# Eight cores, eight layers: a wait among the weight loads, channel sums moved to GpSimd, bf16 signs, merged values, a hidden layer in two pieces

## The chip, the cores and the metric

The kernel runs on the 8 cores of one Trainium2 chip. Every core works on its own two sequences (called streams 0 and 1) of 128 tokens by 256 channels, with its own copy of all weights; the cores exchange nothing. The metric is the device time in microseconds (us) of the slowest of the eight cores. Engines: PE (TensorE) multiplies matrices, DVE (VectorE), ACT (ScalarE) and POOL (GpSimd) do the rest, SP (SyncE) issues nearly all transfers.

## The reference, cut to what matters

`x` has 16 x 128 x 256 values. Eight residual steps follow each other, each on a layer norm of `x`:

```python
x = x + L0_xattn(ln(x), ctx)      # relu(feat @ W_fc.T + b_fc) for x and ctx, 16 heads of 16, + b_v
x = x + L0_ffn(ln(x))             # pick one of 8 experts per token: gates, argmax, low-rank update
x = x + L1_xattn(ln(x), ctx)      # latent attention, 16 heads: kv_c = ctx @ W_kvc, windowed mask
x = x + L1_ffn(ln(x))             # causal attention (k, q, v from latents, RoPE), then 8 experts, top 2 of 7
x = x + L2_xattn(ln(x), ctx)      # one head over ctx
x = x + L2_ffn(ln(x))             # x @ (sign(w) * mean|w|).T + bias
x = x + L3_xattn(ln(x), ctx)      # 32 heads of 8 in 8 groups: v = ctx @ w_v.T, out @ w_o.T + b_o
x = x + L3_ffn(ln(x))             # relu(x @ tern(w_fc).T) ** 2 @ tern(w_proj).T, hidden width 640
```

`tern(w)` is +1, 0 or -1 times the mean of `|w|`. The layer norm's subtraction of the mean is folded into the weights: from each weight matrix its mean over the 256 input channels is taken away ("centred"), so that PE may multiply `x` itself.

## The kernel before, in words

The whole program is written by hand as steps. A step has a name: the layer (`0`, `0f`, `1`, `1f`, `2`, `2f`, `3`, `3f`, where `f` is the second half of a layer), what it does, the stream, and sometimes a group of heads. `prep` steps prepare weights and belong to no stream. One list of steps per engine (`PE_ORDER`, `DVE_ORDER`, `ACT_ORDER`, `POOL_ORDER`) is the order in which that engine issues its work; an engine never passes a step of its own list. Between engines there are only semaphores. PE writes into PSUM through two rings: two large banks for "score" jobs and four small ones for all others; a job takes the next bank of its ring, and PE waits until the job that had it before has been read out.

Steps that matter here, with their lines:

- SP issues in program order (L413 on): `x` of stream 0 (L415), the first weight `fc`, the context `cxT` of stream 0 (L419), the weights of keys and queries (L417), `x` of stream 1 (L420), and then everything else, 14 MB in all.
- `0 ref`, `0 sup` and `0 k` on PE (helper line L1137) need `fc`, then the key weight. On DVE, `0 ask 1` (L763 on) needs `x` of stream 1 and stands before `0 k 0` (L921), whose result the first scores need.
- `prep c in`, `prep c q`, `prep c fc` and `ctx mean` find means over 256 channels: PE multiplies both halves of a weight by a matrix of ones (L1190), and DVE subtracts (L788).
- `masks` on POOL (L507 to L514) builds the masks of one stream, `1 p` (L538) divides latent attention rows, `1f s` (L530) subtracts peaks.
- `1f rows` is the PE step that makes keys, queries and values of layer 1f from the latents (L1511, L1145, L1513); `3 v` makes the values of layer 3 (L1145), `1 kv` the latent values of layer 1.
- `1f gu` (L1145, into `score_psum`, with `wm`) is the first product of the experts, `1f gate` (L1074, L1077) uses it up on DVE, `1f route` (L1055 to L1064) computes the expert weights on DVE.
- `WARM` names steps before which PE multiplies ones by ones (L1154) while it would wait.

The four lists decide all of it: which engine waits for which follows from where a step stands. This is how a mean is taken, and how a step asks for another's result:

```python
for b in range(n):
    ins = T.matmul(bank[:, at:at + wide], ones[:, :], w[:, b * cols + at:b * cols + at + wide], start=(b == 0), stop=(b == n - 1))
...
elif name == "ctx mean":
    pe.wait_ge(cxT_loaded[s], 16)
    mean_of((name, s), cxT[s][:, :])
```

## Time and profile before

| | us |
|---|---|
| median of 3 runs | 187.1 (186.96 to 205.88) |
| the profiled execution | 188.11 |
| its span, slowest core (core 6) | 186.2 |
| spans of the eight cores | 181.8 to 186.2 |

The profile's page, busy time of each engine and the 40 slices of the span (4.66 us each):

```profile
PE 171.3 (92%) x1284; PEld 129.7 (70%) x1284; DVE 121.4 (65%) x544; ACT 91.2 (49%) x229; POOL 63.3 (34%) x96
...
PE   7399799999799999999988999999998989999894
PEclk9759999999999999999999999999999999999999
DMA  5999999969930000000000000000000000000001
```

A digit is the busy share of a slice in tenths (9: 90% or more), in the PEclk row the granted clock of TensorE in tenths of full speed, in the DMA row the mean busy share of the core's 16 DMA engines.
### The profile page before, as it was taken

Reading aid. Unit: us, or ns where it says so; the run is one execution under the profiler, and the core shown is the slowest. Engines: PE = TensorE matmul, PEld = TensorE weight load, DVE = VectorE, ACT = ScalarE, POOL = GpSimd, SP = SyncE. Lnnn points to the kernel's source line nnn. Section 1 sums busy time; section 2 is a strip of 40 time slices with the busy share of each in tenths; the row PEclk is TensorE's granted clock in tenths of the full one; section 3 lists DMA queues with packets and bytes.
Section 4 is the critical chain, followed back from the end, with each engine's and each line's share of the span. In section 5 each row is a group of like instructions: output and inputs, shape, how many; then the busy total and the mean of one; then the engine's idle time right before and its main releaser. Section 6 shows DMA issues by size and latency. Waiting matters only on the chain.

```text
span 186.2 us, 3808 instructions; the slowest of 8 cores (181.8 to 186.2 us)
## 1 busy us (share of the span) xinstructions
PE 171.3 (92%) x1284; PEld 129.7 (70%) x1284; DVE 121.4 (65%) x544; ACT 91.2 (49%) x229; POOL 63.3 (34%) x96
## 2 busy tenths in 40 slices
PE   7399799999799999999988999999998989999894
PEld 7398779867366879594766775455876657696893
DVE  1015829888999999971396726648727697773531
ACT  3023687847454399867234652323315264774230
POOL 4011400216529217090081722200013399882200
PEclk9759999999999999999999999999999999999999
DMA  5999999969930000000000000000000000000001
GB/s 74 260 219 322 222 322 310 308 217 360 328 126 2 0 5 0 0 0 4 0 0 0 5 2 4 0 0 0 0 0 4 2 0 4 0 2 4 0 4 56
DMA packets 5891, 14.73 MB, mean 79 GB/s; under 512 B 2288, under 2 KB 4080, under 8 KB 5360
## 3 DMA queue, kind: packets, MB, share of 16 engines
q1 hardware_dynamic: 5728, 14.41, 26.5%
q8 instruction: 11, 0.18, 0.4%
q10 hardware_dynamic: 144, 0.07, 0.1%
q14 instruction: 8, 0.07, 0.1%
HBM read 14.22 MB, written 0.26 MB: 78 GB/s over the span
## 4 chain that ended last, share of the span: by engine, by line
PE 68%; DVE 17%; POOL 4%; DMA 4%; issue 3%; ACT 2%; SPq 0%; DVEq 0%
PE general_psum L1130 13%; PE score_psum L1145 8%; PE general_psum L1145 7%; PE general_psum L1137 6%; POOL prob_rows L530 4%; PE score_psum L1329 4%; PE general_psum L1496 4%; DMA w<-in_w 4%; PE general_psum L1561 4%; PE general_psum L1416 3%; DVE prob_rows L816 2%; PE general_psum L1389 2%; PE score_psum L1137 2%; PE score_psum L1357 2%; PE score_psum L1179 2%
## 5 line engine op out<-in xcount | busy, mean ns | idle before, releaser
L476 POOL TENSOR_TENSOR rstd<-var_eps,minus_half 128x1 f32<-128x1 f32 (+1 forms) x18 | 10.5, 587 | 72.4 <-DVE var_eps L768 72.3
L1130 PE MATMUL general_psum<-const,prob_rows 128*128 128x128 f32 x194 | 27.0, 277 | 1.5 <-POOL prob_rows L530 1.0
L530 POOL TENSOR_TENSOR prob_rows<-prob_rows,peak 128x512 f32<-128x512 f32 x24 | 24.2, 1040 | 7.3 <-DVE peak L816 7.3
L1130 PEld LDWEIGHTS general_psum<-const,prob_rows 128*128 128x128 f32 x194 | 21.5, 141 | 6.7 <-POOL prob_rows L530 4.2
L816 DVE CUSTOM_DVE_ANT_0 prob_rows<-score_psum,mask 128x128 f32<-128x128 f32 x96 | 20.9, 286 | 2.9 <-PE score_psum L1357 2.6
L655 ACT ACTIVATE probs<-general_psum 128x512 f32<-128x512 f32 x28 | 15.6, 599 | 7.4 <-PE general_psum L1130 6.9
L1145 PE MATMUL score_psum<-wm,zT 128*128 128x512 f32 x32 | 14.4, 592 | 0.0
L562 ACT ACTIVATE big<-general_psum 128x512 f32<-128x512 f32 x16 | 9.2, 594 | 9.0 <-PE general_psum L1130 8.2
L562 ACT ACTIVATE zT<-general_psum 128x256 f32<-128x256 f32 x16 | 6.1, 383 | 13.3 <-PE general_psum L1130 13.1
L538 POOL TENSOR_TENSOR prob_rows<-prob_rows,inverse 128x512 f32<-128x512 f32 x8 | 8.1, 1041 | 13.1 <-DVE inverse L939 13.1
L639 ACT ACTIVATE prob_rows<-prob_rows,peak 128x128 f32<-128x128 f32 x34 | 10.6, 391 | 2.4 <-DVE peak L816 2.4
L816 DVE DVE_READ_ACCUMULATOR2_ANT peak<- 128x1 f32 x130 | 10.8, 83 | 0.0
L1145 PEld LDWEIGHTS score_psum<-wm,zT 128*128 128x128 f32 x32 | 5.8, 190 | 5.8 <-issue 5.7
L1416 PE MATMUL general_psum<-probs,values 128*32 128x128 f32 x256 | 9.0, 276 | 0.1
L653 ACT ACTIVATE probs<-general_psum 128x512 f32<-128x512 f32 (+1 forms) x14 | 7.0, 548 | 2.3 <-PE general_psum L1130 2.2
L1416 PEld LDWEIGHTS general_psum<-probs,values 128*32 128x32 f32 x256 | 7.0, 109 | 1.6 <-issue 1.0
L816 DVE CUSTOM_DVE_ANT_0 prob_rows<-score_psum,causal 128x128 f32<-128x128 f32 x32 | 6.9, 285 | 1.7 <-PE score_psum L1179 1.7
L1329 PE MATMUL score_psum<-kcT,big 128*128 128x128 f32 x64 | 8.0, 278 | 0.0
L1329 PEld LDWEIGHTS score_psum<-kcT,big 128*128 128x128 f32 x64 | 7.5, 192 | 0.6 <-issue 0.6
L1477 PE MATMUL score_psum<-w_query,qcT 96*128 96x512 f32 x16 | 7.7, 604 | 0.0
L1496 PE MATMUL general_psum<-w_out,big 128*128 128x256 f32 x32 | 7.6, 386 | 0.0
L1154 PE MATMUL general_psum<-ones 128*128 128x128 f32 x32 | 6.6, 368 | 1.0 <-POOL ones L462 1.0
(260 smaller groups left out, 373.8 us busy)
## 6 DMA issues: line engine op xcount, KB each, us to landing
wm<-in_wm SPq DMA_DIRECT2D x1, 3072.0 KB, 29.9
w1o<-in_w1o SPq DMA_DIRECT2D x1, 2560.0 KB, 15.4
w1q<-in_w1q SPq DMA_DIRECT2D x1, 1280.0 KB, 11.6
w3f<-in_w3f SPq DMA_DIRECT2D x1, 1280.0 KB, 19.5
w1f<-in_w1f SPq DMA_DIRECT2D x1, 842.0 KB, 19.2
w<-in_w SPq DMA_DIRECT2D x1, 832.0 KB, 21.2
w<-in_w SPq DMA_DIRECT2D x3, 256.0 KB, 7.2
w_query<-in_qr SPq DMA_DIRECT2D x1, 384.0 KB, 15.0
```

Source lines behind the costliest of these rows:

```text
L476: G.tensor_tensor(rstd[s][:, 0:n], var_eps[s][:, 0:n], minus_half[:, 0:n], ALU.pow).then_inc(power_out[s], 1)
L530: G.tensor_tensor(part, part, spread(top[:, a * 4:a * 4 + 4], P), ALU.subtract).then_inc(rows_lowered[s], 1)
L562: S.activation(out, source(bank), ACT.Copy).then_inc(emptied(*job), 1)
L639: ins = S.activation(rows_p[:, own], rows_p[:, own], ACT.Exp, scale=-1.0, bias=top[:, i:i + 1])
L655: S.activation(probs_of(s, layer, g, a)[:, 0:n], bank[:, 0:n], ACT.Exp, scale=-1.0).then_inc(emptied(*job), 1)
L816: ins = V.tensor_tensor_reduce(out=out[:, own], in0=bank[:, own], in1=mask[:, :], scale=scale, scalar=worst, op0=ALU.add, op1=ALU.min, acc ...
L1130: ins = T.transpose(bank[:, b * P:b * P + P], source[:, b * P:b * P + P], ident)
L1137: ins = T.matmul(bank[:, m * P:m * P + P], w[:, b * cols + m * P:b * cols + m * P + P], actT[:, b * P:b * P + P], start=(b == 0), stop=(b ...
L1145: ins = T.matmul(out, actT[:, b * P:b * P + P], w[:, b * cols + at:b * cols + at + wide], start=(b == 0), stop=(b == n - 1))
L1329: ins = T.matmul(bank[:, i * P:(i + 1) * P], big[s][:, h * P:h * P + P], kcT[s][:, :], start=True, stop=True)
L1416: ins = T.matmul(bank[SLOT * row:SLOT * (row + 1), at * P:(at + 1) * P], values[s][:, v * SLOT:(v + 1) * SLOT], held[:, i * P:i * P + P], ...
L1496: ins = T.matmul(bank[:, 0:WIDTH], big[s][:, at:at + P], w_out[:, pair * WIDTH:(pair + 1) * WIDTH], start=(pair == 0), stop=(pair == H1 // ...
```

## The change

- SP issues `x` of stream 0, `fc` and `cxT` of stream 0, then waits until `fc` has landed, and only then issues the rest, in the same order.
- `prep c in`, `prep c q` and `ctx mean` (twice): POOL adds the two halves of the weight (128x256, 128x256, 128x128), and PE multiplies the sum by ones once instead of two halves.
- `prep c fc`: the ternary signs of `w_fc` are also written in bf16, and PE multiplies these by bf16 ones.
- `3 v` is gone (twice): `1 kv` multiplies by both value weights at once and ACT copies both results. The transfers of `w1`, `w1f` and `w3` change in size (128x320 to 128x448, 128x1684 to 128x1428, 128x1664 to 128x1536).
- `1f rows`: the zero blocks are gone; products with 64 rows of the latents each, at rows 64 to 127 and 0 to 63.
- `3f h` and `3f out`: the hidden width of 640 is handed on as 384 and 256, with ReLU and square of the first part on their own.
- `1f route` is split in two steps, keys of layer 3 and some sums get other places in memory, and PE multiplies ones before two more steps.
- All four lists are reordered. On SP nothing changes but the wait.

The reordering at two places. The first is POOL, from the last power before the masks of stream 0 to `1 p`. Before:

```order
L476 TENSOR_TENSOR rstd<-var_eps,minus_half 128x1
L507 CAST seg_f<-seg_i 128x1
L508 TENSOR_SCALAR seg_lo<-seg_f 128x1
L509 TENSOR_SCALAR above<-const,seg_f 128x128
L510 TENSOR_SCALAR mask<-keep_i 128x128
L511 TENSOR_SCALAR mask<-pad_i 128x128
L512 TENSOR_SCALAR below<-const,seg_lo 128x128
L513 TENSOR_TENSOR mask<-mask,causal 128x128
L514 TENSOR_TENSOR mask<-above,below 128x128
L538 TENSOR_TENSOR prob_rows<-prob_rows,inverse 128x512 x8
```

And now (L520 is the sum of `prep c in`, L530 that of `ctx mean 1`, L525 that of `prep c q`):

```order
L495 TENSOR_TENSOR rstd<-var_eps,minus_half 128x1
L542 CAST seg_f<-seg_i 128x1
L543 TENSOR_SCALAR seg_lo<-seg_f 128x1
L544 TENSOR_SCALAR above<-const,seg_f 128x128
L545 TENSOR_SCALAR mask<-keep_i 128x128
L546 TENSOR_SCALAR mask<-pad_i 128x128
L547 TENSOR_SCALAR below<-const,seg_lo 128x128
L548 TENSOR_TENSOR mask<-mask,causal 128x128
L549 TENSOR_TENSOR above<-above,below 128x128
L520 TENSOR_TENSOR w<-w1f 128x256
L530 TENSOR_TENSOR w<-cxT 128x128
L525 TENSOR_TENSOR w<-w 128x256
```

Three sums now stand between the masks and `1 p`, and the one that PE needs for `ctx mean 1` comes behind the masks and behind another sum. The second place is PE in layer 1f, behind `1f rows 1`. Before (L1190 is `prep c fc`, L1130 with `big` `1f qk 1`, L1179 `1f s 1`, L1416 `1f av 0`, the last row `3 v 0`):

```order
L1190 MATMUL score_psum<-w3f,ones 128x512 x2
L1190 MATMUL score_psum<-w3f,ones 128x128 x2
L1130 MATMUL general_psum<-const,big 128x128 x4
L1130 MATMUL general_psum<-const,prob_rows 128x128 x8
L1179 MATMUL score_psum<-big,tB 128x256 x8
L1130 MATMUL general_psum<-const,prob_rows 128x128 x8
L1416 MATMUL general_psum<-probs,values 32x128 x16
L1130 MATMUL general_psum<-const,prob_rows 128x128 x8
L1130 MATMUL general_psum<-const,narrow_out 128x128 x4
L1145 MATMUL general_psum<-w,cxT 128x64 x2
```

And now (L1471 is `1f av 0`, L1230 `1f s 1`, L1241 `prep c fc`):

```order
L1181 MATMUL general_psum<-const,prob_rows 128x128 x16
L1181 MATMUL general_psum<-const,big 128x128 x4
L1471 MATMUL general_psum<-probs,values 32x128 x16
L1230 MATMUL score_psum<-big,tB 128x256 x8
L1181 MATMUL general_psum<-const,narrow_out 128x128 x4
L1241 MATMUL score_psum<-signs,ones_signs 128x512 x2
L1241 MATMUL score_psum<-signs,ones_signs 128x128 x2
L1181 MATMUL general_psum<-const,big 128x128 x2
L1181 MATMUL general_psum<-const,prob_rows 128x128 x8
```

The transposes of stream 0's rows and its `1f av` stand before `1f s 1`, `prep c fc` behind it, and `3 v` is gone.

The diff, cut to its core:

```diff
-W1_NAMES = [("kvc", KB * KVC), ("dq", KB * QC)]
+W1_NAMES = [("kvcv", KB * 2 * KVC), ("dq", KB * QC)]
...
-W3_NAMES = [("q", KB * WIDTH), ("k", KB * WIDTH), ("v", KB * G3 * HD3), ("o", KB * WIDTH)]
+W3_NAMES = [("q", KB * WIDTH), ("k", KB * WIDTH), ("o", KB * WIDTH)]
...
-    ('prep c fc',), ('1f qk', 1), ('1f t', 0, 0), ('1f s', 1), ('1f t', 0, 1), ('1f av', 0, 0), ('1f t', 1, 0),
...
+    ('1f t', 0, 0), ('1f t', 0, 1), ('1f qk', 1), ('1f av', 0, 0), ('1f s', 1), ('1f ao', 0, 0), ('prep c fc',),
+    ('1f o', 0), ('1f t', 1, 0), ('1f out', 0), ('1f t', 1, 1), ('1f h', 0), ('1f av', 1, 0), ('1f router', 0),
+    ('1f ao', 1, 0), ('1f gu', 0, 0), ('1f o', 1), ('1f out', 1), ('1f gu', 0, 1), ('1f h', 1), ('1f m', 0, 0),
...
+    ('0 ask', 0), ('0 ask', 1), ('0 z', 1), ('0 z', 0), ('0 ref rows', 0), ('prep sel',), ('0f ask', 0),
+    ('0 ref rows', 1), ('1 ask', 0), ('0f ask', 1), ('ctx mean', 0), ('masks', 1), ('1 ask', 1), ('masks', 0),
+    ('prep c in',), ('ctx mean', 1), ('prep c q',), ('1 p', 0, 0), ('1 p', 0, 1), ('1 p', 1, 0), ('1 p', 1, 1),
...
+WARM = {('0 zT', 0): 9, ('0 ref', 0): 1, ('0 k', 0): 3, ('1 zT', 0): 2, ('0f onehot', 1): 2, ('1f out', 1): 1,
+        ('2 s', 1, 0): 1, ('3 s', 0, 0): 2, ('3 s', 1, 0): 2, ('3f zT', 1): 1}
...
+        w2f = W0["fc"]
...
+        values3 = [W0["q"][:, s * G3 * SLOT:(s + 1) * G3 * SLOT] for s in range(STREAMS)]
+        keys3 = [w1q[:, s * KB * HPG * P:(s + 1) * KB * HPG * P] for s in range(STREAMS)]
+        signs, ones_signs = sb("signs", KB * FF3, BF16), sb("ones_signs", P, BF16)
...
+        in_sum, q_sum = W0["k"][:, 0:WIDTH], W0["k"][:, WIDTH:2 * WIDTH]
+        ctx_sum = [W0["v"][:, s * P:(s + 1) * P] for s in range(STREAMS)]
...
             sp.dma_start(x_in[0][:, :], A["x"][0]).then_inc(x_loaded[0], 16)
-            for name, at in (("fc", AT_FC), ("k0", AT_K), ("q0", AT_Q)):
+            sp.dma_start(w0[:, AT_FC], A["w0"][:, AT_FC]).then_inc(loaded["fc"], 16)
+            sp.dma_start(cxT[0][:, :], A["ctxT"][0]).then_inc(cxT_loaded[0], 16)
+            sp.wait_ge(loaded["fc"], 16)
+            for name, at in (("k0", AT_K), ("q0", AT_Q)):
                 sp.dma_start(w0[:, at], A["w0"][:, at]).then_inc(loaded[name], 16)
-                if name == "fc":
-                    sp.dma_start(cxT[0][:, :], A["ctxT"][0]).then_inc(cxT_loaded[0], 16)
             sp.dma_start(x_in[1][:, :], A["x"][1]).then_inc(x_loaded[1], 16)
             sp.dma_start(cxT[1][:, :], A["ctxT"][1]).then_inc(cxT_loaded[1], 16)
...
+                elif name == "prep c in":
+                    for t in range(STREAMS):
+                        moved(pool, "0 k", t)
+                    pool.wait_ge(in_scaled, 1)
+                    first = W1F["first"]
+                    G.tensor_tensor(in_sum, first[:, 0:WIDTH], first[:, WIDTH:2 * WIDTH], ALU.add).then_inc(in_added, 1)
+                elif name == "prep c q":
+                    for t in range(STREAMS):
+                        moved(pool, "0 k", t)
+                    pool.wait_ge(loaded["w3"], 16)
+                    G.tensor_tensor(q_sum, W3["q"][:, 0:WIDTH], W3["q"][:, WIDTH:2 * WIDTH], ALU.add).then_inc(q_added, 1)
+                elif name == "ctx mean":
+                    for t in range(STREAMS):
+                        moved(pool, "0 v", t)
+                    pool.wait_ge(cxT_loaded[s], 16)
+                    G.tensor_tensor(ctx_sum[s], cxT[s][:, 0:P], cxT[s][:, P:2 * P], ALU.add).then_inc(ctx_added[s], 1)
...
-                    copy_out((name, s), values1[s][:, 0:KVC], lambda bank: bank[:, 0:KVC])
+                    bank = filled(act, name, s)
+                    S.activation(heads(values3[s][:, :], G3)[:, :, HD0], ones[:, 0:G3], ACT.Copy)
+                    S.activation(heads(values3[s][:, :], G3)[:, :, 0:HD3], heads(bank[:, KVC:2 * KVC], G3), ACT.Copy)
+                    S.activation(values1[s][:, :], bank[:, 0:KVC], ACT.Copy).then_inc(emptied(name, s), 1)
...
+                    cut = FIRST_HIDDEN * P
+                    act.wait_ge(first_hidden[s], 1)
+                    S.activation(big[s][:, 0:cut], bank_of((name, s))[:, 0:cut], ACT.Relu).then_inc(relu_first[s], 1)
                     bank = filled(act, name, s)
-                    S.activation(big[s][:, 0:FF3], bank[:, 0:FF3], ACT.Relu).then_inc(emptied(name, s), 1)
+                    S.activation(big[s][:, cut:FF3], bank[:, 512:512 + FF3 - cut], ACT.Relu).then_inc(emptied(name, s), 1)
...
+                    target = (signs[:, :], w)[i]
                     vec.wait_ge(loaded["w3f"], 16)
                     filled(vec, "prep query")
                     now(V.tensor_scalar(tmp, w, ternary[:, 4 + i:5 + i], None, ALU.is_lt))
-                    V.scalar_tensor_tensor(out=w, in0=w, scalar=ternary[:, 2 + i:3 + i], in1=tmp, op0=ALU.is_gt, op1=ALU.subtract).then_inc(w3f_ready, 1)
+                    V.scalar_tensor_tensor(out=target, in0=w, scalar=ternary[:, 2 + i:3 + i], in1=tmp, op0=ALU.is_gt, op1=ALU.subtract).then_inc(w3f_ready, 1)
...
+                    if of[1] == 0:
+                        vec.wait_ge(router_exp[s], 1)
+                        now(V.tensor_scalar(cell(s, 1), cell(s, 1), 1.0, None, ALU.add))
+                        now(V.reciprocal(cell(s, 1), cell(s, 1)))
+                        take(s, cell(s, 1, N), lone[s][:, 3:4], cell(s, 3, N))
+                        now(V.scalar_tensor_tensor(out=cell(s, 4, N), in0=cell(s, 3, N), scalar=-2.0, in1=cell(s, 1, N), op0=ALU.mult, op1=ALU.add))
+                        continue
...
+                    cut = FIRST_HIDDEN * P
+                    vec.wait_ge(relu_first[s], 1)
+                    V.tensor_tensor(big[s][:, 1024:1024 + cut], big[s][:, 0:cut], big[s][:, 0:cut], ALU.mult).then_inc(relu_squared[s], 1)
                     moved(vec, name, s)
-                    V.tensor_tensor(big[s][:, 1024:1024 + FF3], big[s][:, 0:FF3], big[s][:, 0:FF3], ALU.mult).then_inc(relu_squared[s], 1)
+                    V.tensor_tensor(big[s][:, 1024 + cut:1024 + FF3], big[s][:, cut:FF3], big[s][:, cut:FF3], ALU.mult).then_inc(relu_squared[s], 1)
...
-            def mean_of(job, w, n=KB):
+            def mean_of(job, w, n=KB, lhs=ones):
 
                 bank = free_bank(*job)
                 cols = w.shape[1] // n
                 for at in range(0, cols, 512):
                     wide = min(512, cols - at)
                     for b in range(n):
-                        ins = T.matmul(bank[:, at:at + wide], ones[:, :], w[:, b * cols + at:b * cols + at + wide], start=(b == 0), stop=(b == n - 1))
...
-                    pe.wait_ge(in_scaled, 1)
-                    mean_of((name,), W1F["first"])
+                    pe.wait_ge(in_added, 1)
+                    mean_of((name,), in_sum, 1)
                 elif name == "prep c q":
-                    pe.wait_ge(loaded["w3"], 16)
-                    mean_of((name,), W3["q"])
+                    pe.wait_ge(q_added, 1)
+                    mean_of((name,), q_sum, 1)
                 elif name == "prep c fc":
                     pe.wait_ge(w3f_ready, 1)
-                    mean_of((name,), W3F["fc"])
+                    pe.wait_ge(memsets_done, 1)
+                    mean_of((name,), signs[:, :], lhs=ones_signs)
                 elif name == "ctx mean":
-                    pe.wait_ge(cxT_loaded[s], 16)
-                    mean_of((name, s), cxT[s][:, :])
+                    pe.wait_ge(ctx_added[s], 1)
+                    mean_of((name, s), ctx_sum[s], 1)
                 elif name == "prep sums":
...
-                    T.matmul(bank[:, 0:3 * P], qcT[s][:, :], W1F["up"][:, 0:3 * P], start=True, stop=True)
-                    rows_out(bank[:, 3 * P:4 * P], zT[s], W1F["first"], 2 * P, at=P)
-                    done(T.matmul(bank[:, 512:512 + WIDTH], qcT[s][:, :], W1F["up"][:, 3 * P:3 * P + WIDTH], start=True, stop=True), name, s)
+                    T.matmul(bank[:, 0:2 * P], qcT[s][LATENT:P, :], W1F["up"][LATENT:P, 0:2 * P], start=True, stop=True)
+                    T.matmul(bank[:, 512:512 + P], qcT[s][0:LATENT, :], W1F["up"][0:LATENT, 0:P], start=True, stop=True)
+                    T.matmul(bank[:, 512 + 2 * P:1024], qcT[s][0:LATENT, :], W1F["up"][0:LATENT, P:P + WIDTH], start=True, stop=True)
+                    done(rows_out(bank[:, 512 + P:512 + 2 * P], zT[s], W1F["first"], 2 * P, at=P), name, s)
...
-                    done(blocks_out(bank, W3F["fc"], FF3, zT[s], FB3), name, s)
+                    for m in range(FB3):
+                        for b in range(KB):
+                            ins = T.matmul(bank[:, hidden_at(m):hidden_at(m) + P], W3F["fc"][:, b * FF3 + m * P:b * FF3 + m * P + P], zT[s][:, b * P:b * P + P],
+                                           start=(b == 0), stop=(b == KB - 1))
+                        if m == FIRST_HIDDEN - 1:
+                            ins.then_inc(first_hidden[s], 1)
+                    done(ins, name, s)
...
-                    done(rows_out(bank[:, 0:WIDTH], big[s][:, 1024:1024 + FF3], W3F["proj"], WIDTH, FB3), name, s)
+                    for b in range(FB3):
+                        if b == FIRST_HIDDEN:
+                            pe.wait_ge(relu_squared[s], 2)
+                        ins = T.matmul(bank[:, 0:WIDTH], big[s][:, 1024 + b * P:1024 + b * P + P], W3F["proj"][:, b * WIDTH:(b + 1) * WIDTH],
+                                       start=(b == 0), stop=(b == FB3 - 1))
+                    done(ins, name, s)
```

## Rows read from the trace of the kernel before

**Rows 1.** Spans of the cores: core, us, mean granted TensorE clock.

```profile
core 1: 181.8 us, clock 1.000
...
core 6: 186.2 us, clock 0.982
```

**Rows 2.** Timeline, PE of core 6: start, us, engine, line, [idle <-releaser].

```profile
8.38 2.04 PE L1137 MATMUL general_psum<-zT,w 128*128 128x128 f32 x8 [2.10 <-DMA w<-in_w]
```

**Rows 3.** Timeline, PE of core 1.

```profile
6.29 1.16 PE L1137 MATMUL general_psum<-zT,w 128*128 128x128 f32 x8 [0.32 <-ACT zT L562]
```

**Rows 4.** Timeline, DVE of core 6, start.

```profile
10.39 0.43 DVE L763 BATCH_NORM_STATS2 stats<-x_in 128x6 f32<-128x256 f32 x1 [4.82 <-DMA x_in<-in_x]
...
14.76 1.37 DVE L921 TENSOR_SCALAR big<-general_psum,w,const 128x128 f32<-128x128 f32 x4 [3.54 <-PE general_psum L1137]
```

**Rows 5.** Timeline, DVE of core 1, start.

```profile
8.35 0.43 DVE L763 BATCH_NORM_STATS2 stats<-x_in 128x6 f32<-128x256 f32 x1 [3.09 <-DMA x_in<-in_x]
...
10.31 1.37 DVE L921 TENSOR_SCALAR big<-general_psum,w,const 128x128 f32<-128x128 f32 x4 [1.13 <-PE general_psum L1137]
```

**Rows 6.** DMA issues of core 6: count, KB, us to landing.

```profile
w<-in_w SPq DMA_DIRECT2D x1, 259.0 KB, 7.1
```

**Rows 7.** DMA issues of core 3.

```profile
w<-in_w SPq DMA_DIRECT2D x1, 259.0 KB, 3.3
```

**Rows 8.** Stretches of core 6: busy us, granted clock, DMA share, GB/s.

```profile
4.00:5.00 1.00, 0.67 (x6) 0.47 (x5) 0.34 (x3) 0.00 (x0) 0.44 (x1) 1.00 0.82 72
8.00:9.00 1.00, 0.62 (x3) 0.65 (x4) 0.00 (x0) 0.00 (x0) 0.00 (x0) 0.50 1.07 397
```

**Rows 9.** Timeline, SP of core 6: `x` of stream 1 is issued.

```profile
3.06 0.43 SPq L420 DMA_DIRECT2D x_in<-in_x  x1
```

**Rows 10.** Timeline, POOL of core 6: masks 1, then masks 0.

```profile
47.75 0.75 POOL L512 TENSOR_SCALAR below<-const,seg_lo 128x128 f32<-128x128 f32 x1
...
58.87 1.94 POOL L512 TENSOR_SCALAR below<-const,seg_lo 128x128 f32<-128x128 f32 x1
...
61.30 0.45 POOL L514 TENSOR_TENSOR mask<-above,below 128x128 f32<-128x128 f32 x1
...
111.42 0.73 POOL L542 TENSOR_TENSOR x<-x,tA 128x256 f32<-128x256 f32 x1 [3.62 <-DVE tA L1031]
```

**Rows 11.** Timeline, DVE of core 6, layer 1.

```profile
57.14 0.69 DVE L788 SCALAR_TENSOR_TENSOR w1f<-general_psum,w1f 128x512 f32<-128x512 f32 x1
...
58.66 1.55 DVE L868 SCALAR_TENSOR_TENSOR w3f<-w3f,ternary,w1q 128x1280 f32<-128x1280 f32 x1
...
64.46 0.28 DVE L816 CUSTOM_DVE_ANT_0 prob_rows<-score_psum,mask 128x128 f32<-128x128 f32 x1
```

**Rows 12.** Timeline, PE of core 6: `ctx mean 1`, `1 s 0 0`.

```profile
61.57 0.61 PE L1190 MATMUL general_psum<-cxT,ones 128*128 128x128 f32 x4
62.01 1.95 PE L1329 MATMUL score_psum<-kcT,big 128*128 128x128 f32 x16
```

**Rows 13.** Timeline, PE of core 6, from latents to experts.

```profile
86.25 0.60 PE L1513 MATMUL score_psum<-w1f,qcT 128*128 128x256 f32 x2
...
95.19 0.88 PE L1511 MATMUL score_psum<-w1f,qcT 128*128 128x384 f32 x2 [0.49 <-DVE peak L816]
...
96.88 2.40 PE L1190 MATMUL score_psum<-w3f,ones 128*128 128x512 f32 x8
...
125.56 0.55 PE L1145 MATMUL general_psum<-w,cxT 128*128 128x64 f32 x4
...
133.72 0.60 PE L1130 MATMUL general_psum<-const,big 128*128 128x128 f32 x4
```

**Rows 14.** Busy us, a stretch of core 6: PE, PEld, DVE, ACT, POOL.

```profile
123.50:132.70 9.20, 9.20 (x38) 5.76 (x37) 8.30 (x31) 2.69 (x6) 0.00 (x0) 1.00 0.00 0
```

**Rows 15.** Timeline, DVE of core 6, the last `1f gate`.

```profile
131.58 1.12 DVE L1077 SCALAR_TENSOR_TENSOR big<-prob_rows,expert_w,score_psum 128x128 f32<-128x128 f32 x4
```

**Rows 16.** Timeline, PE of core 6, the end: `3f out 1`.

```profile
179.11 4.48 PE L1145 MATMUL general_psum<-w3f,big 128*128 128x256 f32 x20
```

79 lines of the change are left out of this document (40 added, 39 removed), and 98 rows, old and new, of tables (ACT_ORDER, DVE_ORDER, PE_ORDER, POOL_ORDER).

## The prediction

> **What bounds the kernel now.** I read the cores' spans first. The slowest, core 6, takes 186.2 us, core 1 only 181.8 [rows 1]. Next the timelines of both from the front, to find where they part. DVE's `0 k` starts at 14.76 on core 6 and at 10.31 on core 1 [rows 4, 5]; from there to the end it is 171.4 on the one and 171.5 on the other. So the whole difference between cores is made in the first 15 us, and the rest is one fixed program. What core 6 waits for there: PE begins with `fc` at 8.38 after a wait of 2.10 for that transfer, where on core 1 it begins at 6.29 and waits for ACT alone [rows 2, 3]; and `x` of stream 1 reaches DVE at 10.39 instead of 8.35 [rows 4, 5]. The same transfer of 259 KB takes 7.1 us on core 6 and 3.3 on core 3 [rows 6, 7]. The transfer engines look full (share 0.82 to 1.07), but move 72 GB/s in one microsecond and 397 in another; the granted clock is 0.50 in the later one, the 1.2 GHz level, while PE is 0.62 busy [rows 8].
>
> The rest is bound by PE in the plain sense: in the page's 40 slices it is at 9 nearly everywhere, and in the stretch of the second experts it has no idle time at all, 9.20 of 9.20, while DVE has 8.30 [rows 14]. DVE is close behind, so what is taken from PE counts only until DVE is late. All sums below are for core 6 and made against the profiled execution, 188.11, which is 1.9 more than its span. That execution stands 1.0 above the median of 187.1.
>
> **The wait on SP.** Now `fc` shares the transfer engines with `x` and the context of stream 0 only. I take its landing at core 1's time, about 6.3. The key and query weights and `x` of stream 1, issued until now by 3.06 plus 0.43 [rows 9], are issued behind it, each 0.43: `x` of stream 1 starts at about 7.3 instead of 3.06. At 397 GB/s [rows 8] the two weights (some 256 KB each) and `x` (128 KB) need 1.6 us, and I add 2 for the way from issue to the first bytes, as an estimate: `x` is there at 10.9. `0 k` on core 1 starts 1.96 after `x` came with 1.13 of it idle [rows 5], so `0 k` can start 0.8 after `x`, at 11.7. That is 3.0 sooner than 14.76. Bounds: not sooner than core 1 did, 10.31, a gain of 4.4; and if `x` takes from issue to use the 7.3 us that it took before (3.06 to 10.39 [rows 4, 9]), `0 k` starts at 15.4, a loss of 0.6. I take **-3.0** (range -4.4 to +0.6). Queued behind the wait stand all later transfers, moved some 4 us; the 2.10 for `fc` [rows 2] is core 6's only wait of PE for a transfer, first to last, so I price them at nothing.
>
> **Means by POOL.** The sum of `ctx mean 1` stands behind `masks 0`, whose last row ends at 61.30 + 0.45 = 61.75, and behind the sum of `prep c in`. A POOL operation on 128x256 took 0.73, one on two 128x128 inputs 0.45 [rows 10]. The sum is ready at 61.75 + 0.73 + 0.45 = 62.93. PE comes to `ctx mean 1` at 61.57 [rows 12]: a wait of 1.36. Behind it on PE stands `1 s 0 0`, which ends at 62.01 + 1.95 = 63.96, and DVE takes it at 64.46 [rows 11, 12]: 0.5 is slack. **+0.9**, range 0 (POOL gets to its masks early, since nothing but its own list holds them) to +2.1. The upper end is from L512, which took 1.94 on POOL while DVE ran its 1.55 us operation on `w3f` and 0.75 without it [rows 10, 11]: another such collision costs 1.2. The Trainium skill says why ("SBUF — State Buffer", SBUF: two separate sides: VectorE and GpSimd hold their shared port pair as an exclusive lock, a VectorE operation with two SBUF inputs against a GpSimd one that reads SBUF); the row agrees, and by that rule every sum moved to POOL may be stopped for the length of a DVE subtraction, which makes the sum here 2.1 rather than 0.9.
>
> The halved products save 0.3 (half of 0.61 [rows 12]) for each `ctx mean`, about twice that for `prep c in` and `prep c q`. I price them at nothing, since in layer 1 PE now stands behind POOL and DVE; 0.3 to 1.5 of gain is the other end. `prep c in` on DVE, 0.69 [rows 11], moves from before a wait to behind `1 s 0 1`, into DVE's row of score work: **+0.3**, range 0 to 0.7. The two new `WARM` products are each half of a row of 0.61 [rows 12] and stand where PE waits: nothing, 0.3 each if it doesn't.
>
> **Less for PE in layers 1f to 3.** `prep c fc` is 2.40 in 8 instructions [rows 13]; in bf16 there are 4, so 1.2 less if they keep their length (0 to 2.1 less otherwise). `1f rows`: the 256 columns' row of 0.60 [rows 13] can run beside the others, since it now uses the other 64 rows: 0.6 less for each stream. `3 v`, 0.55 [rows 13], goes twice. Together 1.2 + 1.2 + 1.1 = 3.5. Off it goes the second `1f rows`, 0.6, before which PE waits 0.49 for DVE [rows 13]: nothing gained by being early there. And 1.0 more: the last `1f gate` ends on DVE at 131.58 + 1.12 = 132.70, PE takes its result at 133.72 [rows 13, 15], and DVE is 8.30 of 9.20 busy on the way [rows 14], so that much is all PE can advance against DVE before it waits, while two of the savings fall in or just before that stretch. **-1.9**, range -3.0 to -0.5. `1f route` in two steps moves no work.
>
> **The end.** `3f out 1` begins at 179.11 straight behind `3f h 1` [rows 16], with no wait, so handing the hidden layer on in two pieces can only add operations on ACT and DVE beside PE: **0**.
>
> **Sum.** -3.0 + 0.9 + 0.3 - 1.9 = -3.7, and 188.11 - 3.7 = **184.4 us**. Against the median of 187.1 this is -1.4%: the 1.0 by which the profiled execution stands higher comes from the slow start of its slowest core, which the wait takes away on whichever core has it, so I keep 184.4 as the forecast for the median too. A measurement can tell 2% here: below 183.4 is faster, above 190.8 slower.
>
> **Rivals.**
>
> *POOL in time.* `masks 0` depends on nothing of this stage; a POOL that starts it sooner hides the sums. For it: POOL is busy a third of the time. Against: one list, and layer 1's powers before it. Time 188.11 - 3.0 + 0.3 - 1.9 = 183.5.
>
> *PE counts in full.* The 9.20 of 9.20 [rows 14] says that each microsecond off PE is one off the end. Then the last term is -3.0, the time 183.3, with POOL in time 182.4. Against: DVE's slack of 1.0.
>
> *The wait brings nothing.* `fc` was first but one in the queue already; what was issued behind it may never have stood in its way, so it lands as late as before, on core 6 at 8.38. Against: it took 3.3 on one core and 7.1 on another [rows 6, 7], so something else than its size makes the time. The first term becomes -0.9 to 0, the time 186.5 to 187.4. The Trainium skill ("DMA: Bandwidth & Descriptors", Queues, rings and completion order) has each transfer engine take the descriptors of one queue in ring order, which is this rival's mechanism; no row here separates the engines.
>
> *Slower: the transfers behind the wait come late.* `fc` lands at 8.38 all the same, the three transfers are issued by 9.7 and take 7.1 [rows 6]; `x` is there at 16.8, `0 k` starts at 17.6 to 18.2 with PE at 0.50 of its clock [rows 8], 2.8 to 3.4 late. 188.11 + 3.4 + 0.9 + 0.3 - 1.9 = 190.8. It decides from a start of `0 k` at 18.2 on. Against: less is in flight than before, so transfers should be shorter.
>
> **Chances.** Forecast 0.42 (its own range 183.2 to 186.2), POOL in time 0.20, PE in full 0.13, wait brings nothing 0.20, slower 0.05. Below 183.4 lie all of PE in full, half of POOL in time, and a quarter of the forecast's own spread: 0.35. Above 190.8: 0.05. Between: 0.60. The range 182.0 to 187.2 holds the first three and most of the fourth.
>
> **What would show it.** In the changed kernel's trace: spans of the eight cores within 2 us of each other, `0 k` on DVE at 11 to 13 on all; `fc` of 3.5 to 5.2 us from issue to landing; a wait of PE for POOL's sum of about 1.4 at `ctx mean 1`, and DVE late at `1 s 0 0` by half of it or more; `prep c fc` at 1.2 or less; no idle time of PE between the hidden layer and the end. The forecast falls if `fc` takes 7 again on any core, if `0 k` starts after 14, or if PE has new waits for DVE of over 1.5 in the experts.

## The result: 190.97 us, slower than before, and the profile after

Four executions of the changed kernel took 189.94, 190.91, 191.03 and 193.62 us, median 190.97; the kernel before 186.96 to 188.18 beside them (and 205.88 once), median 187.64. The ratio is 1.0153, with a 95% interval of 1.0102 to 1.0204: 1 to 2% slower. Ratios, here and below, leave out the executions that ran in a slower state (here 193.62 and 205.88); medians hold them. The forecast was 184.4 with a range to 187.2.

The profiled execution took 189.94. The cores' spans, core by core (they answer to [rows 1]):

```profile
core 0: 187.5 us, clock 0.991
core 1: 182.6 us, clock 1.000
core 2: 183.2 us, clock 1.000
core 3: 186.7 us, clock 0.991
core 4: 186.6 us, clock 1.000
core 5: 187.7 us, clock 0.991
core 6: 188.0 us, clock 1.000
core 7: 186.3 us, clock 0.991
```

The forecast had them level, within 2 us of each other. They are further apart than before (182.6 to 188.0, where it was 181.8 to 186.2), and every core is later than it was. The page, busy time and slices:

```profile
PE 165.9 (88%) x1274; PEld 124.8 (66%) x1274; DVE 121.3 (65%) x546; ACT 91.6 (49%) x233; POOL 65.6 (35%) x101
...
PE   7629799899889699999988699999998989999894
```

PE is 5.4 us less busy than before (171.3) on a core that is 1.8 us later. So the work was taken away as described, and more than its worth went into waiting. Core 6 was the slowest in both profiled executions, so its timeline can be cut at the same five steps in both:

| core 6, us | before | after | difference |
|---|---|---|---|
| start to `0 k` on DVE | 14.76 | 15.24 | +0.48 |
| `0 k` to `1 s 0 0` on PE | 47.25 | 49.39 | +2.14 |
| `1 s 0 0` to `1f rows 0` | 23.05 | 23.16 | +0.11 |
| `1f rows 0` to the first `1f moe` | 44.76 | 43.81 | -0.95 |
| from there to the end | 56.38 | 56.40 | +0.02 |

The five add up to 1.8, the whole difference of the spans. The first two are where the time went; the fourth is half of what was forecast.

**The start.** PE of core 6 (start, us, engine, line, what was made from what, idle time before and its releaser):

```profile
7.26 1.13 PE L1188 MATMUL general_psum<-zT,w 128*128 128x128 f32 x8 [1.18 <-DMA w<-in_w]
...
13.48 1.13 PE L1188 MATMUL general_psum<-tB,w 128*128 128x128 f32 x8 [3.52 <-DMA w<-in_w]
```

The first row answers to [rows 2]: `fc` is there at 7.26 instead of 8.38, 1.1 sooner. The second is new. PE has multiplied all that `fc` and the context allow, and stands 3.52 us before the key weight, which SP issued only after `fc` had landed. On five of the eight cores PE has this wait, of 0.44 to 3.52; before, no core had it. But the key weight was not the last to come. SP and DVE of core 6 (answering to [rows 9, 4]):

```profile
7.99 0.43 SPq L438 DMA_DIRECT2D x_in<-in_x  x1
```
```profile
14.44 0.43 DVE L804 BATCH_NORM_STATS2 stats<-x_in 128x6 f32<-128x256 f32 x1 [9.07 <-DMA x_in<-in_x]
14.90 0.18 DVE L805 BATCH_NORM_AGGREGATE mean_var<-stats 128x2 f32<-128x6 f32 x1
15.12 0.15 DVE L809 TENSOR_SCALAR var_eps<-mean_var 128x1 f32<-128x1 f32 x1
15.24 1.37 DVE L963 TENSOR_SCALAR big<-general_psum,w,const 128x128 f32<-128x128 f32 x4
```

`x` of stream 1, issued behind the two weights, is there at 14.44, 1.0 after the key weight, and DVE goes from its statistics straight to `0 k` at 15.24, with no idle time between. So it is on cores 1, 3, 4, 5 and 6. On cores 0, 2 and 7 DVE waits another 0.24 to 0.43 for PE's product. In the kernel before DVE had `x` at 10.39 on core 6 and stood 3.54 us for PE [rows 4].

**Layer 1.** POOL of core 6 between the masks of stream 1 and the sum that PE needs (rows answering to [rows 10]):

```profile
49.26 0.18 POOL L542 CAST seg_f<-seg_i 128x1 f32<-128x1 int32 x1 [3.45 <-DMA pad_i<-in_pad]
...
57.64 1.25 POOL L545 TENSOR_SCALAR mask<-keep_i 128x128 f32<-128x128 uint8 x1
58.96 1.89 POOL L546 TENSOR_SCALAR mask<-pad_i 128x128 f32<-128x128 int32 x1
...
62.18 0.97 POOL L549 TENSOR_TENSOR above<-above,below 128x128 f32<-128x128 f32 x1
63.12 0.72 POOL L520 TENSOR_TENSOR w<-w1f 128x256 f32<-128x256 f32 x1
63.80 0.46 POOL L530 TENSOR_TENSOR w<-cxT 128x128 f32<-128x128 f32 x1
```

and PE of cores 6, 1 and 7 at `ctx mean 1`, with `1 s 0 0` behind it:

```profile
64.31 0.49 PE L1241 MATMUL general_psum<-w,ones 128*128 128x128 f32 x2 [1.72 <-POOL w L530]
...
58.89 0.49 PE L1241 MATMUL general_psum<-w,ones 128*128 128x128 f32 x2 [1.72 <-POOL w L530]
59.22 1.95 PE L1384 MATMUL score_psum<-kcT,big 128*128 128x128 f32 x16
...
61.00 0.49 PE L1241 MATMUL general_psum<-w,ones 128*128 128x128 f32 x2 [1.71 <-POOL w L530]
61.32 3.31 PE L1384 MATMUL score_psum<-kcT,big 128*128 128x128 f32 x16
```

The wait is 1.71 or 1.72 on all eight cores. It is not the late `pad_i` (3.45 on core 6, none of which reaches PE, since POOL then stands for DVE before the masks of stream 0), but the order of POOL's list. On core 7 the sixteen products behind the wait take 3.3 us where core 1 needs 1.95. The same four microseconds behind the wait, of cores 7 and 1 (us, busy time of PE, PEld, DVE, ACT, POOL, granted clock, DMA share, GB/s):

```profile
61.30:65.30 4.00, 4.00 (x24) 4.00 (x23) 1.47 (x7) 0.00 (x0) 0.33 (x1) 0.57 0.01 4
...
59.20:63.20 4.00, 4.00 (x38) 4.00 (x37) 2.83 (x19) 1.56 (x5) 0.32 (x1) 1.00 0.02 4
```

After 1.71 us without work the granted clock of core 7 is at 1.2 GHz for most of the stretch (0.57 is the mean), that of core 1 stays at 2.4. Cores 5 and 7 come to `1f rows 0` 24.80 after `1 s 0 0`, the six others 23.14 to 23.16: 1.65 lost on top of the wait.

**Layer 1f.** Stretches from `1f rows 0` to the first `1f moe`, core 6 before and after:

```profile
85.06:129.82 44.76, 42.91 (x272) 27.71 (x271) 27.32 (x136) 18.58 (x46) 11.35 (x13) 1.00 0.00 1
...
87.79:131.60 43.81, 39.49 (x265) 25.20 (x264) 27.08 (x136) 17.77 (x43) 11.30 (x13) 1.00 0.00 1
```

The numbers behind the comma are busy times, PE's first. PE works 3.42 us less and is idle for 4.32 instead of 1.85, so 2.47 of the 3.42 came back as waiting. The largest new wait is at `prep c fc` (core 1):

```profile
101.76 0.70 PE L1241 MATMUL score_psum<-signs,ones_signs 128*128 128x512 bf16 x4 [1.37 <-DVE peak L857]
```

### The profile page after: what moved, and what is told of

It is laid out like the page before. It is cut to its first block, busy times and chain, and to the rows that moved or that the text cites. A ratio compares the mean times of both kernels' runs of the same rounds, so it can differ in the third digit from the quotient of the medians.

```text
span 188.0 us, 3803 instructions; the slowest of 8 cores (182.6 to 188.0 us)
## 1 busy us (share of the span) xinstructions
PE 165.9 (88%) x1274; PEld 124.8 (66%) x1274; DVE 121.3 (65%) x546; ACT 91.6 (49%) x233; POOL 65.6 (35%) x101
## 4 chain that ended last, share of the span: by engine, by line
PE 40%; DVE 15%; DMA 14%; POOL 12%; SPq 11%; issue 4%; ACT 2%; POOLq 0%; DVEq 0%
DMA pad_i<-in_pad 11%; PE general_psum L1181 8%; DVE prob_rows L857 6%; PE score_psum L1196 6%; SPq L448 6%; PE general_psum L1617 4%; POOL prob_rows L565 3%; DMA w<-in_w 3%; PE general_psum L1471 3%; PE score_psum L1645 2%; PE score_psum L1412 2%; PE general_psum L1658 2%; PE general_psum L1196 2%; POOL prob_rows L573 2%; PE general_psum L1551 2%
## 5 line engine op out<-in xcount | busy, mean ns | idle before, releaser
L690 ACT ACTIVATE probs<-general_psum 128x512 f32<-128x512 f32 x28 | 15.4, 597 | 4.6 <-PE general_psum L1181 4.3
L857 DVE CUSTOM_DVE_ANT_0 prob_rows<-score_psum,mask 128x128 f32<-128x128 f32 x64 | 13.8, 287 | 2.8 <-PE score_psum L1412 2.6
L857 DVE DVE_READ_ACCUMULATOR2_ANT peak<- 128x1 f32 x130 | 10.9, 84 | 0.0
L804 DVE BATCH_NORM_STATS2 stats<-x_in 128x6 f32<-128x256 f32 x2 | 0.9, 428 | 12.5 <-DMA x_in<-in_x 12.5
L1205 PE MATMUL general_psum<-ones 128*128 128x128 f32 x38 | 7.3, 345 | 1.0 <-POOL ones L480 1.0
L857 DVE CUSTOM_DVE_ANT_0 prob_rows<-score_psum,above 128x128 f32<-128x128 f32 x32 | 7.1, 287 | 1.7 <-PE score_psum L1384 1.7
L1205 PEld LDWEIGHTS general_psum<-ones 128*128 128x128 f32 x38 | 6.8, 257 | 1.6 <-POOL ones L480 1.0
```

What stands on the lines that cost most here:

```text
L690: S.activation(probs_of(s, layer, g, a)[:, 0:n], bank[:, 0:n], ACT.Exp, scale=-1.0).then_inc(emptied(*job), 1)
L857: ins = V.tensor_tensor_reduce(out=out[:, own], in0=bank[:, own], in1=mask[:, :], scale=scale, scalar=worst, op0=ALU.add, op1=ALU.min, acc ...
L1205: T.matmul(bank[:, 0:P], ones[:, :], ones[:, :], start=True, stop=True)
```

## The experiments

Each ran beside the kernel before on the same chip. All numbers of a core's stretch below are from the start of one step to the start of another, as in the table above.

| version | median us | ratio to before (95%) |
|---|---|---|
| changed kernel | 190.97 | 1.0153 (1.0102 to 1.0204) |
| before + wait on SP | 190.56 | 1.0142 (1.0093 to 1.0192) |
| changed, no wait | 189.29 | 1.0095 (1.0059 to 1.0132) |
| changed, `ctx mean 1` early on POOL | 187.65 | 1.0014 (0.9989 to 1.0038) |
| both | 187.07 | 0.9982 (0.9951 to 1.0014) |
| both, `prep c fc` at its old place | 189.09 | 1.0027 (0.9988 to 1.0066) |
| both, signs in f32 | 189.50 | 1.0098 (1.0056 to 1.0140) |
| both, wait on SP four transfers later | 186.66 | 0.9958 (0.9934 to 0.9982) |
| no wait, sums in POOL's gap | 188.13 | 1.0020 (0.9987 to 1.0053) |
| changed, no wait, ones in PE's wait | 187.89 | 1.0049 (1.0017 to 1.0081) |
| before + wait four transfers later | 187.63 | 1.0032 (0.9998 to 1.0065) |
| later wait and sums in the gap | 186.24 | 0.9964 (0.9937 to 0.9992) |

The runs stand in three groups, each on a chip of its own: the four from "before + wait on SP" on, the four from "both, `prep c fc` at its old place" on, and the last three. So the versions are compared by the ratios, not by the medians; 0.01 is 1.9 us.

### The wait on SP, alone and taken away

The first is the kernel before with the wait added, the second the changed kernel without it:

```diff
             sp.dma_start(cxT[0][:, :], A["ctxT"][0]).then_inc(cxT_loaded[0], 16)
+            sp.wait_ge(loaded["fc"], 16)
```
```diff
-            sp.wait_ge(loaded["fc"], 16)
```

> The kernel before, with the wait on SP alone. Theory S (the start): holding back the key and query weights and x of stream 1 until fc has landed brings fc about 1 us sooner but delays what is behind it, so 0 k on DVE starts at 10.3 to 15.5 depending on the core, at least 0.5 later than before on most; slowest core 0.5 to 1.5 us later, about 188.5. Rival N (neutral): the cores' starts scatter by themselves and the wait does nothing to them: within 0.3 us of the kernel before, about 187.5. The forecast's own step (0 k 3.0 sooner on the slowest core) would give 184.6. PE is to show a wait for the key weight behind 0 sup that the kernel before has on no core.

> The changed kernel without the wait on SP, all else as changed. Theory S: 0.5 to 1.5 us faster than the changed kernel (190.9), so about 189.9, and no wait of PE for the key weight. Rival N: 190.9 as before. Under both the wait of 1.7 us for POOL's sum at ctx mean 1 stays, on every core.

Alone the wait costs 1.4%, some 2.7 us, more than theory S had said, and rival N falls. In the changed kernel it costs less: by the ratios 0.6% (1.0153 against 1.0095), 1.1 us, as theory S had it, and 0.3% where POOL's sum is early (1.0014 against 0.9982, below). In both pairs the intervals overlap, so that the size of it there is not settled. In the first version the start is as expected (`0 k` at 10.36 to 14.17, PE waits of 1.9 to 2.9 for the key weight on four cores), but that is not all. From `0 k` to `1 s 0 0` its cores took 46.94 to 51.80 us, against 46.87 to 48.46 before. (The profiled execution was this version's slowest, 192.11: its rows show what waits, not the usual size.) Core 5, first ACT, then PE:

```profile
29.82 0.42 ACT L602 ACTIVATE w2f<-w2f_rows 128x256 f32<-128x256 f32 x1 [4.02 <-DMA w2f_rows<-in_w2f]
...
31.26 0.77 PE L1131 MATMUL general_psum<-const,narrow_out 128*128 128x128 f32 x4 [3.06 <-ACT narrow_out L563]
```

ACT stands for 4.02 us before `w2f_rows`, in a step that nobody needs soon (`prep 2`), and PE stands for 3.06 behind ACT's next step. Behind that wait the granted clock of core 5 fell too (0.58 from 31 to 35 us), so the 51.80 holds both. What the wait moves on SP is not only three transfers but every later one. The new ACT list has `prep 2` later, and there the wait for `w2f_rows` is 1.0 at most (core 6) and stops nobody; that is a part of the new lists that pays for the wait. That it is why the wait costs less in the changed kernel is likely, but no run moves `prep 2` alone.

Where the price of the start comes from is seen in the cores of all profiled executions, those of the versions below among them. Without a wait (seven executions, 56 cores) `fc` takes 3.3 to 7.7 us, 5.3 in the mean, and over 6.0 on 23 cores. With the early wait (three executions, 24 cores) it takes 3.4 to 6.0, 4.8 in the mean, and over 6.0 on none. So the wait does free `fc`, by 1.7 at the slow end and 0.5 in the mean, and pays for it with the key weight and `x` of stream 1 issued 2.5 to 5 us later.

### POOL's late sum

```diff
-    ('0 ref rows', 1), ('1 ask', 0), ('0f ask', 1), ('ctx mean', 0), ('masks', 1), ('1 ask', 1), ('masks', 0),
-    ('prep c in',), ('ctx mean', 1), ('prep c q',), ('1 p', 0, 0), ('1 p', 0, 1), ('1 p', 1, 0), ('1 p', 1, 1),
+    ('0 ref rows', 1), ('1 ask', 0), ('0f ask', 1), ('ctx mean', 0), ('ctx mean', 1), ('masks', 1), ('1 ask', 1), ('masks', 0),
+    ('prep c in',), ('prep c q',), ('1 p', 0, 0), ('1 p', 0, 1), ('1 p', 1, 0), ('1 p', 1, 1),
```

> The changed kernel with the wait on SP, and on POOL the sum of ctx mean 1 right behind that of ctx mean 0, ahead of both masks. Theory P (POOL late): the wait of 1.7 us at ctx mean 1 goes, 1 s 0 0 starts 47.3 us after 0 k on DVE as in the kernel before instead of 48.8 to 49.6, and no core drops its clock behind that wait (1.65 us more on two cores in the changed kernel); about 1.5 us less on an undisturbed core, 1.5 to 2.5 on the slowest: 188.4 to 189.4. Rival: masks 0 or the scores' readers on DVE become the bound in its place and less than 0.5 is gained.

> Both: no wait on SP, ctx mean 1's sum early. If S and P are right and independent, what is left of the change is the 0.9 us that layers 1f on gain: 187.6 - 0.9 = 186.7, range 186.0 to 187.3, so at most 0.5% faster than the kernel before. If 188.5 or more comes out, a third cost is missing from the account.

187.65 and 187.07. One entry of one list, in the same kernel, with the same work, is worth 1.4% of the changed kernel by the ratios (1.0153 against 1.0014), 2.6 us, and 1.1%, 2.1 us, in the kernel without the wait on SP (1.0095 against 0.9982). PE has no wait for POOL's sum on any core; `0 k` to `1 s 0 0` is 47.0 to 48.3 instead of 48.7 to 49.6, and no core loses its clock there (`1f rows 0` comes 23.27 to 23.30 after `1 s 0 0` on all sixteen). That is about the upper end of the 1.5 to 2.5 expected, and more than the 1.4 and 1.7 by which this stretch is shorter in the mean of the cores. The rule of the slowest core fits the rest, since each of the eight may lose its clock in each execution, and one is enough. Theory P holds. Both edits together give 187.07 against an expected 186.7, within the range, and no third cost of size is missing. This version is not to be told from the kernel before (0.9951 to 1.0014).

### Does the wait cost the clock?

In the changed kernel without the wait on SP, PE multiplies ones ahead of its wait for the sum:

```diff
+                    if s == 1:
+                        bank = bank_of((name, s))
+                        free(pe, name, s)
+                        for _ in range(5):
+                            T.matmul(bank[:, 0:P], ones[:, :], ones[:, :], start=True, stop=True)
                     pe.wait_ge(ctx_added[s], 1)
```

> The changed kernel without the wait on SP (189.3), and ahead of its wait for ctx mean 1's sum PE multiplies ones by ones five times (some 1.1 us). Theory C (clock): POOL's late sum costs twice, by the wait itself, 0.9 or 1.7 us, and on cores whose wait was 1.7 by 1.65 us of work at half clock behind it. With PE busy in the wait the second part goes: from 1 s 0 0 to 1f rows 0 every core shows 23.15, none 24.8, while 0 k to 1 s 0 0 stays at 49.1 to 49.4. Time 188.2 to 188.9. Rival: the granted clock falls on those cores for another reason (a whole die, what runs on the neighbours), and 24.8 comes up on some cores again: 189.3.

1.0049 against 1.0095 without the ones. Core 1:

```profile
59.35 1.28 PE L1278 MATMUL general_psum<-ones 128*128 128x128 f32 x10
61.23 0.49 PE L1240 MATMUL general_psum<-w,ones 128*128 128x128 f32 x2 [0.60 <-POOL w L529]
```

The sum comes as late as ever: `0 k` to `1 s 0 0` is 49.0 to 49.4. But `1 s 0 0` to `1f rows 0` is 23.15 or 23.16 on all eight cores. Without the ones the same kernel had 24.70 to 24.79 on three of eight, just the three whose wait was 1.72; it was 0.90 to 0.92 on the five others. This is what was expected, and the time too. But the two profiles differ in more than the edit. On the five cores with the short wait the clock had fallen already, some 11 us before, behind an idle stretch of 1.15 that all eight have. Core 1 of the kernel without the ones (PE at that stretch, and the four microseconds behind it):

```profile
46.34 0.33 PE L1180 MATMUL general_psum<-const,onehot 128*128 128x128 f32 x1 [1.15 <-DVE onehot L1026]
...
48.00:52.00 4.00, 4.00 (x22) 2.26 (x22) 3.79 (x14) 0.06 (x1) 0.82 (x3) 0.61 0.51 179
```

PE came to its wait some 0.8 later there and waited so much less, so these cores do not show that a wait of 0.9 leaves the clock alone. And with the ones no core lost its clock at the earlier place either, where nothing was changed. The profiles alone would leave the rival, a clock that falls for a reason of its own. What decides is the sum of all executions that the ratios count: the mean granted clock of a core lies under 0.995 on 41 of 48 cores without the ones, on 28 of 96 with them, and on 35 of 88 where the sum is early and there is no wait. The kernel before, beside them, had 45 of 184 and 44 of 216, so that the chip does not make the difference. A late sum costs the clock, and products in the wait give it back; why the earlier place is spared too stays open. That no wait at all is better still (0.9982 against 1.0049) shows the size of the first part: it is what the ones cannot buy back.

### What bf16 and the place of `prep c fc` are worth

Both start from the version without the wait and with the early sum. First `prep c fc` back to its old place in PE's and DVE's lists, then the signs in f32:

```diff
-    ('1f t', 0, 0), ('1f t', 0, 1), ('1f qk', 1), ('1f av', 0, 0), ('1f s', 1), ('1f ao', 0, 0), ('prep c fc',),
+    ('prep c fc',), ('1f t', 0, 0), ('1f t', 0, 1), ('1f qk', 1), ('1f av', 0, 0), ('1f s', 1), ('1f ao', 0, 0),
```
```diff
-                    mean_of((name,), signs[:, :], lhs=ones_signs)
+                    mean_of((name,), W3F["fc"])
```

> The version without the wait on SP and with ctx mean 1's sum early, and prep c fc (still bf16) back between 1f rows 1 and the transposes on PE, and between 1f rows 1 and 1f s 1 on DVE. Theory Q: behind 1f s 1, prep c fc waits 1.37 us for a score bank that DVE has not read, and its subtraction of 1.48 us on DVE lies in the chain that computes the expert weights, so half of what bf16 saves is given back there; at the old place both lie where PE and DVE had room. From 1f rows 0 to the first 1f moe 43.8 becomes 42.3 to 43.2, the time 186.0 to 186.6. Rival: at the old place PE waits for DVE's rotation (big of 1f rows 1) anyway, and 43.8 stays or becomes 44.2.

> The version without the wait on SP and with ctx mean 1's sum early, with the signs kept in f32 (their mean by PE in 8 instructions). By the forecast's step, bf16 is worth 1.2; by the trace prep c fc shrank from 2.40 to 0.70, so PE has 1.7 more to do between 1f s 1 and 1f o 0. If PE's own work decides there: 1.0 to 1.7 slower than with bf16, about 188.4. If DVE's chain behind it decides: under 0.5, about 187.3.

Theory Q falls. At its old place `prep c fc` takes its 0.70 without a wait, and `1f rows 0` to the first `1f moe` is 43.80 to 43.81 on four cores, just what it was. Core 1:

```profile
92.64 0.70 PE L1240 MATMUL score_psum<-signs,ones_signs 128*128 128x512 bf16 x4
...
98.40 0.66 PE L1180 MATMUL general_psum<-const,narrow_out 128*128 128x128 f32 x4
100.97 0.44 PE L1180 MATMUL general_psum<-const,big 128*128 128x128 f32 x2 [1.91 <-DVE big L878]
```

PE is free of the product and stands 1.91 us for DVE's division of `1f ao 0`, whose result comes when it came before, 19.9 after `1f rows 0`. Behind `1f s 1` the product only fills a hole that DVE makes. On four cores it is worse: with the hole unfilled, 44.93 to 45.39, and the clock of core 5 is at 0.79 in the four microseconds from 99 on, where core 1 has 1.00. All eight have the same hole of 1.91. With the bf16 product in it, the stretch is 43.79 to 43.82 on all 64 cores of the eight other profiled executions. So the new place gains nothing by itself and keeps the clock; in the time this is not clear of noise (1.0027 against 0.9982).

The f32 signs cost 1.2% (0.9982 against 1.0098), with 45.34 to 45.36 instead of 43.80 on every core:

```profile
100.94 2.40 PE L1240 MATMUL score_psum<-w3f,ones 128*128 128x512 f32 x8 [1.37 <-DVE peak L856]
```

Behind that wait PE's own work decides: 2.40 - 0.70 = 1.7 more on PE, 1.55 in the stretch. Here bf16 is worth 1.55. That is more than the whole 0.95 that the stretch gained: without bf16 it is 45.35, 0.6 longer than in the kernel before. All the rest of the change there, `3 v` and the zero blocks gone and the lists reordered, costs 0.6 on balance; which part of it costs was not tried.

### The wait elsewhere, the sums elsewhere

SP's wait behind the issue of `x` and context of stream 1, and POOL's sums where POOL is idle:

```diff
             sp.dma_start(cxT[1][:, :], A["ctxT"][1]).then_inc(cxT_loaded[1], 16)
+            sp.wait_ge(loaded["fc"], 16)
```
```diff
-    ('0 ref rows', 1), ('1 ask', 0), ('0f ask', 1), ('ctx mean', 0), ('masks', 1), ('1 ask', 1), ('masks', 0),
-    ('prep c in',), ('ctx mean', 1), ('prep c q',), ('1 p', 0, 0), ('1 p', 0, 1), ('1 p', 1, 0), ('1 p', 1, 1),
+    ('0 ref rows', 1), ('1 ask', 0), ('0f ask', 1), ('ctx mean', 0), ('masks', 1), ('ctx mean', 1), ('prep c in',), ('1 ask', 1), ('masks', 0),
+    ('prep c q',), ('1 p', 0, 0), ('1 p', 0, 1), ('1 p', 1, 0), ('1 p', 1, 1),
```

> The version without the wait on SP and with ctx mean 1's sum early, and SP waits for fc behind the issue of x and the context of stream 1, before all later transfers. It asks which transfers stand in fc's way. If it is the key and query weights and x of stream 1 (640 KB), fc lands as without a wait (up to 7.5 us) and the cores' 0 k at 10.2 to 14.8; if it is what comes later, fc lands as with the wait, within 6.0 on all cores. Time: within 0.5 of the version without the wait (187.1) if the transfers of layer 1 keep their room, 1 to 3 more if pad_i or w2f_rows land too late.

> The version without the wait on SP, with the sums of ctx mean 1 and prep c in on POOL between masks 1 and 1 ask 1, where POOL has 5.5 us with nothing to do. Theory P: no wait of PE for either sum, as with the sum behind ctx mean 0, and masks 1 is not held up: 0 to 0.5 us less than 187.1. Rival: these sums now meet DVE's operations of the expert choice of stream 1 (0f gate and pick) and slow them by as much.

> The kernel before, with SP's wait for fc behind the issue of x and the context of stream 1. In the kernel before with the early wait (190.6) PE waited at its front for the key weight, and ACT for w2f_rows by 2 to 4 us, which PE felt by up to 3. Theory S: the first half of that goes, the second stays in part, since w2f_rows is still issued some 3 us later than without a wait: 188.0 to 189.5, so slower than the kernel before, where the same wait cost the version with the new lists nothing. Rival: fc landing decides alone, and it is 187.4.

> All four new lists, bf16, merged values; the wait on SP behind the context of stream 1, and POOL's sums of ctx mean 1 and prep c in between masks 1 and 1 ask 1. If the two edits add (late wait 186.7, sums in the gap 46.9 to 47.3 from 0 k to 1 s 0 0 on most cores): 186.3 to 186.9, 0.3 to 0.7% faster than the kernel before. If what the gap gives is lost in the scatter of the start: 186.7 to 187.5.

With the later wait, on the 24 cores of the three profiled executions that have it, `fc` takes 3.2 to 6.8 us, 5.1 in the mean, and over 6.0 on 10 of 24: much as without a wait (23 of 56), where the early wait had none. So it is the transfers between the two places, the key and query weights, `x` and the context of stream 1, that stand in `fc`'s way; and these are the next ones needed. No core has a wait for the key weight then. In the kernel before, the later wait came out at 187.63, ratio 1.0032 (0.9998 to 1.0065), under the expected 188.0 to 189.5 and nearer to the rival's 187.4: a cost is not shown by the time. The profile, which shows a slower execution of it (189.42), has what theory S named: ACT stands 3.83 and 2.52 us for `w2f_rows` on cores 1 and 5, and `0 k` to `1 s 0 0` is 51.79 and 50.49 there. With the new lists the later wait costs nothing, 0.9958 against 0.9982 without a wait; their intervals overlap, so that it helps is not shown.

The sums in the gap give 46.9 to 47.3 from `0 k` to `1 s 0 0` on six cores (47.0 to 47.6 on six with the sum ahead of the masks), but the time did not follow: 188.13, ratio 1.0020, where 0 to 0.5 less than 187.1 was expected, and in the profiled execution the slowest core had its `0 k` at 14.51. What the gap is worth is shown neither way. The last version has both and is 0.9964 of the kernel before (0.9937 to 0.9992), as expected, but not by the way expected: its `0 k` to `1 s 0 0` is 47.1 to 48.4, with only two of eight cores within the 46.9 to 47.3, and it is no better than the later wait alone (0.9958). Its spans are 181.2 to 183.8:

```profile
core 2: 181.2 us, clock 0.998
core 3: 183.8 us, clock 1.000
```

The change as meant, with the wait and the sums at other places, is 0.4% faster than the kernel before, and 1.9% faster than the changed kernel.

## Why the prediction was wrong

The forecast was 184.4 and the profiled execution took 189.94, 5.5 more: 3.5 of it is the first term, 1.2 the second, 0.95 the work taken off PE, less 0.2 on the third. The last 1.0, from there to the median of 190.97, was priced at nothing by "I keep 184.4 as the forecast for the median too".

**The wait on SP, -3.0: wrong in sign, and the main error.** The step that failed is "`x` is there at 10.9". It came at 14.44 on core 6. It was issued at 7.99 instead of 7.3, as `fc` landed later than the 6.3 assumed, and took 6.45 from issue to use, where the sum had 3.6, from 397 GB/s and 2 us for which no row stands. The next step, `0 k` 0.8 after `x`, was right: 15.24. The key weight, behind the same wait, was nearly as late: issued at 7.15, it let PE go on at 13.48, 6.3 us for 256 KB. The trace of before had such times (7.1 for `fc` [rows 6], 7.3 for `x`): the duration of a transfer's own row was the number to take, not a rate. The prediction had this as its upper bound, 15.4 and +0.6, and core 6 measured 15.24 and +0.48; the error was to choose near the lower end. Its own sign of falling, `0 k` after 14, is there on cores 0, 3 and 6. Besides, the price of nothing for all later transfers rested on PE's waits alone. ACT's and POOL's own waits for `w2f_rows` and `pad_i` were in the trace of before (1.2 and 2.3 us on core 3), and PE's wait for ACT is what they become: up to 3.06 in the kernel before with the wait alone. In the changed kernel no such wait of PE is seen, so this step cost the forecast little, but not for the reason given.

**Means by POOL, +0.9: right in place and sign, too small.** The wait is 1.72, forecast 1.36. The rest is the masks of stream 0, which take 6.9 us on core 6 where they took 6.6: three rows stretch beside DVE's work now, 1.25, 1.89 and 0.97, and three did before, the 1.94 of [rows 10] and these:

```profile
56.57 0.84 POOL L510 TENSOR_SCALAR mask<-keep_i 128x128 f32<-128x128 uint8 x1
57.47 1.30 POOL L511 TENSOR_SCALAR mask<-pad_i 128x128 f32<-128x128 int32 x1
```

The stretch from `0 k` to `1 s 0 0` grew by 1.59 on core 1, the wait less a tenth for the halved product. On core 6 it grew by 2.14, as PE there also came 0.54 later to the wait. Of the 0.5 of slack 0.12 came back: `1 s 0 0` to `1f rows 0` is 23.16 with the wait and 23.28 without. What no step had is the second cost, a granted clock at 1.2 GHz behind the wait, 1.65 us on some cores. With eight cores and the slowest counted, a loss that hits two or three cores of eight sets the time in most executions: taking the wait away was worth 2.1 to 2.6.

By the Trainium skill's page "SBUF — State Buffer" ("SBUF: two separate sides", the lock on the port pair of VectorE and GpSimd) the prediction had 2.1 for this term, with the new sums stopped by a DVE subtraction. The trace agrees with the rule at the masks: the row of 1.89 runs beside a DVE operation of 1.55 with two inputs in SBUF (L910). But no sum was stopped (0.72, 0.46 and 0.73, the times that [rows 10] have for their sizes), so that 2.1 lies near core 6's 2.14 by luck.

**`prep c in` on DVE, +0.3:** +0.11 for the whole stretch, +0.23 where no wait for POOL stands ahead of it (23.28 against 23.05), within its range.

**Less for PE, -1.9: -0.95.** The mechanism was right, the size off by half. The step that failed is "1.0 more", the slack that DVE leaves. The work taken off PE is 3.42 us (forecast 3.5), but the parts are not those of the sum, and that they meet is luck: `prep c fc` gave 1.7 instead of 1.2, from 2.40 to 0.70; `1f rows` gave 0.22 and 0.29 instead of 0.6 twice, since the next step now starts 1.50 and 1.40 behind its start instead of 1.72 and 1.69; `3 v` gave 0.39 instead of 0.55 each time, by when the next step starts; and the halved `prep c q` (1.03 to 0.60), priced elsewhere, lies in the stretch too. Waits ate 2.47 of it (forecast 1.6), because DVE's division of `1f ao 0` and not its last `1f gate` is where PE runs up against DVE first. The looser reading was to take one slack near the end of the stretch for the whole of it.

**The end, 0:** right. `3f h` to the end is 11.6 in both.

Of the rivals, "slower: the transfers behind the wait come late" has the mechanism that came true, `x` late behind the wait, with the wrong condition: `fc` did come sooner. It got 0.05. Its 190.8 lies next to the measured 190.97 by luck, since it has 3.4 for the start, where 0.48 was measured. "The wait brings nothing" falls: with the early wait `fc` takes over 6.0 us on none of 24 cores, without it on 23 of 56. The Trainium skill ("DMA: Bandwidth & Descriptors", "Queues, rings and completion order") says that each transfer engine takes descriptors in ring order. If that alone set the time, nothing issued behind `fc` could delay it; these counts speak against it as the whole story, and no run here shows what the engines do in between. "POOL in time" and "PE counts in full" fall with the waits of 1.72 and of 2.47.

One thing stays open: `0 k` starts anywhere between 10.2 and 15.2 on the cores of the versions, another set of cores each time. What makes `fc` take 3.3 us on one core and 7.5 on another of the same execution was not found; with it each version's time scatters by a microsecond or two.

## What to carry to other kernels

A wait put on the engine that issues transfers delays every transfer behind it: look for the next one that each engine needs, ahead of the gain of the first, and look at the waits of all engines for transfers, not of the bound engine alone. Price a transfer by the row of one like it in the same stretch of the program, not by a rate. Work moved to an idle engine goes behind what stands in that engine's list; put it where nothing long stands in front of it and not next to where its result is wanted. A new wait of PE is to be priced with the products behind it at half clock too, and where the slowest of eight cores counts that price is paid often; products put into such a hole cost no time here and kept the clock.

## What the runs showed of the hardware

Behind an idle stretch of 1.7 us of PE the granted clock fell to 1.2 GHz on 2 of 8 cores in one execution and on 3 of 8 in another, where the five others had lost it some 11 us before, behind a stretch of 1.15 that all eight have; with 1.28 us of products in the hole it fell on none of 8. Each time it cost 1.55 to 1.65 us. The same hole of 1.91 us in layer 1f cost four cores of eight 1.1 to 1.6 us and four nothing. A product of bf16 ones and signs took 0.70 for 1280 columns in 4 instructions, the same in f32 2.40 in 8, so more than the halved count of instructions. A load of 259 KB, the second that each core issues, took 3.2 to 7.7 us from issue to landing, and over 6.0 only where more than the 128 KB of a context was issued before it had landed.
